# Work between the expert passes as a pipeline of up to four chunks, with a reworked phase and norm computation

### Which function is being tuned?

```python
x = x + 0.5 * _L1_ffn_ref(_layernorm(x), ...)      # pass 0
x = x + _L1_attn_ref(_layernorm(x), ...)
x = x + 0.5 * _L1_ffn_ref(_layernorm(x), ...)      # pass 1
x = x + 0.5 * _L2_ffn_ref(_layernorm(x), ...)      # pass 2
x = x + _L2_attn_ref(_layernorm(x), ...)
x = x + 0.5 * _L2_ffn_ref(_layernorm(x), ...)      # pass 3
...
# in _L1_attn_ref
phi = x5 * theta
cos_b, sin_b = (jnp.cos(phi), jnp.sin(phi))
poly = w[0] + w[1] * x5 - w[2] * jnp.square(x5)
...
num_re, num_im, den = jnp.split(jnp.cumsum(merged, axis=1), 3, axis=-1)
inv_den = 1.0 / jnp.maximum(den, jnp.float32(0.0001))
re = (num_re * inv_den).reshape(b, l, K, H * M)
im = (num_im * inv_den).reshape(b, l, K, H * M)
mean_sq = (jnp.sum(jnp.square(re), -1) + jnp.sum(jnp.square(im), -1)) / (2.0 * H * M)
rs = jax.lax.rsqrt(mean_sq[..., None] + 1e-05)
y = re * rs * norm_scale[:H * M] @ W_re + im * rs * norm_scale[H * M:] @ W_im
return y.reshape(b, l, D) * x_gate @ out_proj_w
# in _L1_ffn_ref
logits = (xf @ Wr + br) / TAU
top_val, top_idx = jax.lax.top_k(logits, 2)
```

### What does the change do?

The work of a chunk becomes a list of stages (combine and front, back, first half of the routing, second half), and at each step of the pass every stage runs for a different chunk, all merged into one order. Pass 1 has four stages, pass 3 three, pass 2 three (one of them only the combine), pass 0 two, with the folds in the first half of the routing. The two halves of the routing get PSUM banks of their own; the second half reuses two banks for both halves of the shared network, one after the other. In back1 the phase m+1 is made before the products of phase m are formed; the angle is taken in turns, with its remainder exact after two instructions and a subtraction, so that six VectorE instructions become three. The division by den is dropped: its square is added to the sum of squares before the root, which ScalarE makes. Table loads of ScalarE are asked for by hand in more places.

```diff
-A1_BACK = ("phi0 range0 - sin0 re0 im0 square0 phi1 range1 - y0 q0 sin1 re1 im1 square1 phi2 range2 - y1 q1".split()
-           + "sin2 re2 im2 square2 phi3 range3 - y2 q2 sin3 re3 im3 square3 - y3 q3 inv t - rs f - out add".split())
+A1_BACK = ("phi0 range0 sin0 phi1 range1 sin1 re0 im0 square0 y0 q0 phi2 range2 sin2 re1 im1 square1 y1 q1".split()
+           + "phi3 range3 sin3 re2 im2 square2 y2 q2 inv re3 im3 square3 y3 q3 t rs f out add".split())
 A2 = NORM_PARTS + "kv kv_copy et et_copy ew ew_copy m m_copy out add".split()
-ROUTE_CHUNK = ("center square var rstd norm trh rows logits lt top1 top2 gexp sh v0 v1 weights sd rank shared pos".split())
+ROUTE_A_PARTS = "center square var rstd norm trh rows logits lt".split()
+ROUTE_B_PARTS = "sh0 top1 v0 sh1 top2 v1 gexp sd rank weights shared pos".split()
...
+RA_BANK, RB_BANK = 2, 4
...
 def chunk_parts(f, c):
 
-    front, back = [], []
+    stages = []
     if f > 0:
-        front += [("combine", f - 1, c, k) for k in ("sum", "acc")]
+        front = [("combine", f - 1, c, k) for k in ("sum", "acc")]
+        front += [("front1", f, c, k) for k in A1_FRONT] if f == 1 else []
+        front += [("mix2", f, c, k) for k in A2] if f == 3 else []
+        stages.append(front)
     if f == 1:
-        front += [("front1", f, c, k) for k in A1_FRONT]
-        back += [("back1", f, c, k) for k in A1_BACK]
-    if f == 3:
-        front += [("mix2", f, c, k) for k in A2]
+        stages.append([("back1", f, c, k) for k in A1_BACK])
     if f < len(FFNS):
-        back += [("route", f, c, k) for k in ROUTE_CHUNK]
-    return front, back
+        folds = range(c * FOLDS // B, (c + 1) * FOLDS // B) if f == 0 else ()
+        stages.append(merged([("routeA", f, c, k) for k in ROUTE_A_PARTS], [("fold", 0, i, "") for i in folds]))
+        stages.append([("routeB", f, c, k) for k in ROUTE_B_PARTS])
+    return stages
 
 
 def middle_parts():
 
     out = []
     for f in range(len(FFNS) + 1):
-        for c in range(-1, B):
-            front = chunk_parts(f, c + 1)[0] if c + 1 < B else []
-            folds = [("fold", 0, i, "") for i in range(c * FOLDS // B, (c + 1) * FOLDS // B)] if f == 0 and c >= 0 else []
-            out += merged(front, chunk_parts(f, c)[1] if c >= 0 else [], folds)
+        chunks = [chunk_parts(f, c) for c in range(B)]
+        depth = len(chunks[0])
+        for step in range(B + depth - 1):
+            out += merged(*[chunks[step - k][k] for k in range(depth) if 0 <= step - k < B])
         if f < len(FFNS):
...
-                        after(route_steps[1], f * B + c - 1, "row1")
+                        after(d, c - 1, "add")
...
-                        after(route_steps[2], f * B + c - 1, "rb")
+                        after(d, c - 1, "t")
...
-                if part == "sh":
-                    if c == 0:
-                        pe.wait_ge({1: s_w1, 2: s_w2}[layer], 16)
+
+            def route_b(f, c, part):
+                n, layer = f * B + c, FFNS[f]
+                p, a, d = routeB_steps
+                e = EXPERTS[layer]
+                h = H[:, (c % 2) * T:(c % 2 + 1) * T]
+                if part in ("sh0", "sh1"):
+                    j = int(part[2])
+                    if j == 0:
+                        after(routeA_steps[2], n, "h")
+                        if c == 0:
+                            pe.wait_ge({1: s_w1, 2: s_w2}[layer], 16)
+                        else:
+                            after(d, n - 1, "rb")
                     else:
-                        after(d, n - 1, "shared")
-                    for j in range(2):
-                        mm(PS[:, 2 + 2 * j, :], shared_weights(layer, "sg", j), h, start=True, stop=True)\
-                            .then_inc(p.mark(f"g{j}"), 1)
-                        mm(PS[:, 3 + 2 * j, :], shared_weights(layer, "su", j), h, start=True, stop=True)\
-                            .then_inc(p.mark(f"u{j}"), 1)
+                        after(a, n, "act0")
+                    mm(PS[:, RB_BANK, :], shared_weights(layer, "sg", j), h, start=True, stop=True)\
+                        .then_inc(p.mark(f"g{j}"), 1)
+                    if j == 1:
+                        after(d, n, "v0")
+                    mm(PS[:, RB_BANK + 1, :], shared_weights(layer, "su", j), h, start=True, stop=True)\
+                        .then_inc(p.mark(f"u{j}"), 1)
...
                     after(d, c, "g3")
+                    nc.scalar.preload_act_table_set(SILU_SET)
                     run(sg, sg, ACT.Silu).then_inc(a.mark("sg"), 1)
                     after(d, c, "cl1")
+                    nc.scalar.preload_act_table_set(NORM_SET)
                     run(M1T["p"], M1T["p"], ACT.Exp).then_inc(a.mark("p"), 1)
 
             def back1(f, c, part):
@@ -1248,12 +1279,14 @@
                 if part[:-1] == "sin":
                     m = int(part[-1])
 
+                    odd = "_" if m % 2 else ""
+                    r, cos, sin = M1T["r" + odd], M1T["cos" + odd], M1T["sin" + odd]
                     after(d, c, f"r{m}")
-                    run(M1T["abs"], M1T["r"], ACT.Abs).then_inc(a.mark(f"abs{m}"), 1)
-                    run(M1T["sin"], M1T["r"], ACT.Sin).then_inc(a.mark(f"sin{m}"), 1)
+                    nc.scalar.preload_act_table_set(SILU_SET)
+                    run(cos, r, ACT.Abs).then_inc(a.mark(f"abs{m}"), 1)
+                    run(sin, r, ACT.Sin, scale=-TURN).then_inc(a.mark(f"sin{m}"), 1)
                     after(a, c, f"abs{m}")
-                    run(M1T["cos"], M1T["abs"], ACT.Sin, scale=-1.0, bias=epsc[:, 2:3])\
-                        .then_inc(a.mark(f"cos{m}"), 1)
+                    run(cos, cos, ACT.Sin, scale=-TURN, bias=epsc[:, 2:3]).then_inc(a.mark(f"cos{m}"), 1)
...
+                if part == "inv":
+                    after(d, c, "dmax")
+                    run(M1T["d2"], M1T["dm"], ACT.Square, scale=(2 * H1 * M1 * LN_EPS) ** 0.5).then_inc(a.mark("d2"), 1)
                 if part == "rs":
                     nc.scalar.preload_act_table_set(NORM_SET)
                     after(d, c, "t")
-                    run(M1T["t"], M1T["t"], ACT.Ln, scale=1.0 / (2 * H1 * M1), bias=eps).then_inc(a.mark("lnq"), 1)
+                    run(M1T["t"], M1T["t"], ACT.Ln, scale=1.0 / (2 * H1 * M1)).then_inc(a.mark("lnq"), 1)
...
+            def route_b(f, c, part):
+                n, layer = f * B + c, FFNS[f]
+                p, a, d = routeB_steps
                 if part == "gexp":
                     after(d, n, "diff")
+                    nc.scalar.preload_act_table_set(NORM_SET)
                     run(tcol[:, 5, :], tcol[:, 4, :], ACT.Exp).then_inc(a.mark("gexp"), 1)
-                if part == "sh":
...
                     if part[:-1] == "phi":
 
-                        ts(f"phi{m}", phi, xv, smallc("a1_theta", m), None, ALU.mult)
-                        need(f"phi{m}")
-                        ts(f"q{m}", k, phi, INV_2PI, ROUND, ALU.mult, ALU.add)
-                        need(f"q{m}")
-                        ts(f"k{m}", k, k, ROUND, None, ALU.subtract)
+                        if m:
+                            need(f"r{m - 1}")
+                        ts(f"u{m}", u, xv, smallc("a1_theta", m), None, ALU.mult)
+                        need(f"u{m}")
+                        ts(f"k{m}", k, u, ROUND, None, ALU.add)
                     if part[:-1] == "range":
                         need(f"k{m}")
-                        stt(f"r1_{m}", phi, k, -TWO_PI_HI, phi, ALU.mult, ALU.add)
-                        need(f"r1_{m}")
-                        stt(f"r2_{m}", phi, k, -TWO_PI_LO, phi, ALU.mult, ALU.add)
-                        need(f"r2_{m}")
-                        ts(f"r{m}", M1T["r"], phi, PI_IN, -PI_IN, ALU.min, ALU.max)
+                        stt(f"r{m}", M1T["r_" if m % 2 else "r"], k, -ROUND, u, ALU.add, ALU.subtract)
                     for z, turn in (("re", "cos"), ("im", "sin")):
                         if part[:-1] == z:
                             after(a, c, f"cos{m}")
-                            tt(f"{z}{m}", M1T[z], pwp, M1T[turn], ALU.mult)
+                            tt(f"{z}{m}", M1T[z], pwp, M1T[turn + ("_" if m % 2 else "")], ALU.mult)
                             need(f"{z}{m}")
                             if m:
                                 after(p, c, f"y{z}{m - 1}")
+                                after(a, c, f"sq{z}{m - 1}")
                             v.tensor_tensor_scan(M1T[f"n{z}"], ones[:, :], M1T[z], 0.0, ALU.mult, ALU.add)\
                                 .then_inc(d.mark(f"n{z}{m}"), 1)
                 if part == "inv":
 
-                    ts("dmax", M1T["inv2"], den, 1e-4, None, ALU.max)
-                    need("dmax")
-                    v.reciprocal(M1T["inv"], M1T["inv2"]).then_inc(d.mark("inv"), 1)
-                    need("inv")
-                    tt("i2", M1T["inv2"], M1T["inv"], M1T["inv"], ALU.mult)
+                    ts("dmax", M1T["dm"], den, 1e-4, None, ALU.max)
```

(128 more changed lines are left out.)

47 lines of the change are left out of this document (18 added, 29 removed), and 4 rows, old and new, of the table ROUTE.

### What does the profiler show before the change?

How to read it: one execution, slowest core, us unless ns; L and a number is a source line. 1 busy time by engine, 2 the same in 40 slices (tenths; PEclk the granted TensorE clock), 3 DMA queues, 4 the chain that set the end, 5 groups by cost and what they waited for, 6 DMA issues and landing times.

```text
span 3571.7 us, 38786 instructions
## 1 busy us (share of the span) xinstructions
PE 2738.0 (77%) x9058; PEld 1391.5 (39%) x9058; DVE 1972.4 (55%) x4270; ACT 1590.5 (45%) x2549; POOL 537.9 (15%) x553
## 2 busy tenths in 40 slices
PE   6997776799886995555565698769877797956659
PEld 2342222244333772222221376447644475412223
DVE  5666888676333336667777433443233333667756
ACT  3445666344232443444443244434344342456743
POOL 0000000000133330101100233343322331000000
PEclk9998888899877997677677799889988899976679
DMA  9100000000000110000000211211110112000000
GB/s 399 53 0 0 0 0 0 0 0 0 8 23 30 50 47 24 12 12 19 12 6 6 81 50 58 72 42 53 51 41 26 45 54 65 0 0 0 0 0 23
DMA packets 82631, 121.85 MB, mean 34 GB/s; under 512 B 16045, under 2 KB 69833, under 8 KB 80292
## 3 DMA queue, kind: packets, MB, share of 16 engines
q1 hardware_dynamic: 64932, 85.76, 7.3%
q0 software_dynamic: 17536, 34.13, 2.9%
HBM read 57.68 MB, written 64.50 MB: 34 GB/s over the span
## 4 chain that ended last, share of the span: by engine, by line
PE 45%; DVE 16%; ACT 12%; issue 5%; DMA 2%; POOL 1%; SPq 0%; DVEq 0%; ACTq 0%; POOLq 0%
PE PS L992 11%; PE PS L1011 5%; DVE MT L1649 3%; PE PS L1000 3%; PE PS L705 3%; PE PS L713 2%; ACT L1136 2%; DVE WB L1658 2%; PE PS L721 2%; PE PS L931 2%; PE PS L978 2%; DVE MT L1808 1%; PE PS L940 1%; PE PS L933 1%; PE PS L909 1%
## 5 line engine op out<-in xcount | busy, mean ns | idle before, releaser
L1452 POOL DMA_INDIRECT hs_scratch<-rows,posi x256 | 250.1, 977 | 1923.8 <-ACT fin L1131 1168.8
L2013 DVE TENSOR_TENSOR hm<-ge,PS 128x384 f32<-128x384 f32 (+1 forms) x292 | 157.0, 538 | 392.2 <-ACT ge L1328 326.2
L1459 POOL DMA_INDIRECT y_scratch<-yv,yi x292 | 283.9, 972 | 523.8 <-DVE yi L2024 514.7
L992 PE MATMUL PS<-WA,hT 128*128 x600 | 223.5, 496 | 1.0 <-ACT hT L1323 1.0
L1170 ACT ACTIVATE actb<-PS,SM 128x512 f32<-128x512 f32 x144 | 99.0, 687 | 260.0 <-PE PS L705 203.2
L992 PE MATMUL PS<-WB,hT 128*128 x568 | 207.8, 489 | 2.1 <-ACT hT L1323 0.8
L1333 ACT ACTIVATE hmT<-PS 128x384 f32<-128x384 f32 x292 | 143.4, 491 | 138.5 <-PE PS L1000 138.5
L1328 ACT ACTIVATE ge<-PS 128x384 f32<-128x384 f32 (+1 forms) x292 | 139.7, 478 | 135.8 <-PE PS L992 135.5
L2022 DVE TENSOR_SCALAR yv<-PS,got 128x128 f32<-128x128 f32 x292 | 102.3, 350 | 146.2 <-PE PS L1016 83.8
L1323 ACT ACTIVATE hT<-PS 128x128 f32<-128x128 f32 x292 | 81.0, 278 | 217.3 <-PE PS L978 217.3
L852 PE MATMUL PS<-MT,SM 128*128 128x512 f32 x128 | 101.5, 909 | 99.1 <-DVE MT L1808 99.1
(11 more groups left out here) (379 smaller groups left out, 5648.1 us busy)
## 6 DMA issues: line engine op xcount, KB each, us to landing
hs_scratch<-WA SPq DMA_DIRECT2D x12, 2112.0 KB, 41.6
got<-hs_scratch SPq DMA_DIRECT2D x292, 66.0 KB, 1.8
back<-y_scratch SPq DMA_DIRECT2D x32, 512.0 KB, 4.0
WA<-in_w SPq DMA_DIRECT2D x1, 7296.0 KB, 20.3
WB<-in_w SPq DMA_DIRECT2D x1, 4736.0 KB, 13.7
y_scratch<-yv,yi POOLq DMA_INDIRECT x292, 2.2
hs_scratch<-rows,posi POOLq DMA_INDIRECT x256, 2.3
bias<-bias_scratch SPq DMA_DIRECT2D x150, 0.8 KB
```

Source lines behind the costliest of these rows:

```text
L992: last = mm(out, hT[:, odd, :], w[:, bass.ds(e * (2 * fw) + k * fw, fw)], start=True, stop=True)
L1452: pool.indirect_dma_start(hs_d[:, :], bass.IndirectOffsetOnAxis(ap=posi[:, c % 2, t, k:k + 1], axis=0), rows[:, c % 2, k, t, :], None).the ...
L1459: pool.indirect_dma_start(y_d[:, :], bass.IndirectOffsetOnAxis(ap=yi[:, g % SENT:g % SENT + 1], axis=0), yv[:, g % SENT, :], None, bounds_ ...
L2013: v.tensor_tensor(hm[:, odd, 0:fw], ge[:, odd, 0:fw], PS[:, 2 + odd, 0:fw], ALU.mult)\
```

### How long did it take before?

| what | value |
|---|---|
| median of 3 runs | 3576.89 us (3576.09 to 3580.89) |
| profiled execution, its own time | 3573.57 us |
| span of the profiled execution | 3571.7 us |
| PE (TensorE matmul) busy | 2738.0 us, 77% |
| DVE (VectorE) busy | 1972.4 us, 55% |
| ACT (ScalarE) busy | 1590.5 us, 45% |
| POOL (GpSimd) busy | 537.9 us, 15% |
| mean granted clock of PE | 0.856 |

### Faster or slower?

The kernel now needs 5.9% less time.

The changed kernel takes 3365.12 us (median of 3 runs, 3363.08 to 3371.47) against 3576.89 us; the ratio is 0.9409, 95% interval 0.9387 to 0.9432. The profiled execution has a span of 3361.3 us; PE is busy 2656.3 us (79%), DVE 1877.0 (56%), ACT 1663.7 (49%), at a mean granted clock of 0.882.

The account below looks back on a forecast made before the run. Pass 1 was taken as latency-bound with VectorE's work as floor, pass 0 as PE-bound once split. Savings of 188, 31, 22 and 10 us sum to 251: 3577 - 251 = 3326, predicted 3325 us, range 3255 to 3410 (8 in 10).

Parts of the forecast that it names:

- 32 were to be gained: Passes 2 and 3: savings of 10 us in pass 2 and 22 us in pass 3.
- the 85%: Pass 1: VectorE's busy share of a full step with four chunks in flight, hence a step of 53 us.
- the factor of 1.8: Pass 1: six filling and draining steps estimated at 1.8 times the first chunk's 113 us alone, 206 us.
- The 188 forecast: Pass 1: saving of 188 us, from 659 to 471 us, with five full steps and six that fill and drain.
- Nine full steps: Pass 0: nine steps of about 17 us, PE-bound after splitting a chunk in halves, 153 us instead of 184.
- 31 us forecast: Pass 0: saving of 31 us, 153 us instead of 184.
- a gain of 10 us: Pass 2: saving put at 10 us, with no working given.
- a gain of 22: Pass 3: saving of 22 us, a chunk near 21 us instead of 25.3, held there by the serial mixer.
- two extra steps: Pass 3: two added steps costing about 12 us, set against the shorter chunk time.
- The rival: Pass 1: four merged stages block each other, eleven steps of 65 us, 715 in all, kernel 3633 us; slower 0.03.

### Why was the prediction right in its time, and where its terms were off?

The forecast was 3325 us, from 3255 to 3410; the measured time is 3365 us, 212 less than before where 251 were forecast. Two of its terms missed, in opposite directions: pass 0 gained 19.5 us more than forecast, while passes 2 and 3 became 19 us longer where 32 were to be gained. That the first makes up for a part of the second is luck.

**The main cause.** Of the 210 us by which the span fell, 180 come from pass 1 (the chunk pass with the mixer of layer 1), which goes from 678 to 498 us, and 50 from pass 0; passes 2 and 3 give back 19. In pass 1 three things do it, each measured by undoing it alone: with the arithmetic of before put back (six DVE instructions per phase, a reciprocal and its products) the pass took 587 us, so the shorter arithmetic is worth 89 us; with each phase made after the products of the one before, 539 us, so making it ahead is worth 41; with two stages instead of four, 550 us, so the deeper pipeline is worth 52. Together 182, near the 180 measured. They were never undone together, but the kernel with two stages, which keeps the other two, gains 128 in pass 1, near their 130. On the whole kernel the deeper pipeline matters less, since the split of the routing into two stages costs passes 2 and 3 what it gains elsewhere: with two stages as before and all the rest of the change it took 3382 us, so that 195 of the 212 us (3577 - 3382) come without further stages.

**Pass 1: right in its numbers, and in its mechanism but for one part.** The prediction said that the chunk waits for latency, that 10.9 us of DVE work go and 45 stay, that a full step is 53 us with DVE 85% busy, and that the pass falls from 659 to 471. Measured: a step of 51.9 us with DVE busy 44.0 of it, 85%; and for the pass, without the 29.5 us from the last chunk's first row to the first tile's result, 468.7 us. With the old arithmetic put back DVE worked 55.1 us and the step took 63.1: what DVE does there counts in full. Five full steps of 52.6 us leave 206 us of the 468.7 for the six that fill and drain, as forecast. But the 85% and the factor of 1.8 behind these 206 us had no row under them; that both came out is luck. And the filled holes were put down to four chunks in flight alone. Making each phase ahead, which the prediction doesn't price, has a part in it: without it DVE waited 7.6 us per step for the cosine with four chunks in flight, and the step took 57.6 us. The 188 forecast became 180 because the pass of before ended sooner than seven full periods: its last one was 68.8 us, not 78. The Trainium skill, "VectorE: DVE Perf Modes", section "Rules for kernel authors", advises to minimise the count of operations of chained DVE work. These traces agree, with 0.43 us for each tensor_scalar and 0.69 for each scalar_tensor_tensor saved.

**Pass 0: the step right, the count of steps off.** The prediction expected that splitting the routing in two makes PE the limit, with a step of 17 us; 17.1 were measured, with PE busy 15.3 of it. That lies below the 18.2 us that PE needed per chunk before, and the prediction doesn't say how PE would become faster. It did, with a higher granted clock: PE was busy 15.3 us per chunk at 0.90, where the same work had taken 19.0 at 0.78. In each step PE still waited 1.8 us for a norm. Nine full steps were charged against eight periods of before, and 31 us forecast, where 50 were gained: the first rows left at 955.3 us, as before at 955.0, so that filling cost nothing, and the last period was 12.4. Of the 50 us, 35 were there in the kernel with two stages too. What did this (the new order inside the routing and of the folds, its PSUM banks or its table loads) no run separates.

**Passes 2 and 3: wrong, and this is the step that failed.** The prediction gave pass 2 a gain of 10 us, without working, and pass 3 a gain of 22: a step near 21 us instead of 25.3, less about 12 for two extra steps. Instead they became 15.5 and 3.6 us longer. With the routing of these passes in one stage, and all else changed, they took 159.6 and 224.3 us, 8 and 23.5 less than before; so the split, which was to bring the gain, takes 24 and 27 away. That the unsplit gains lie near the forecast 10 and 22 (its period in pass 3 is 21.3 us) is chance, since they come from another order than the one forecast.

In pass 2 the split, in which the first half of one chunk's routing runs beside the second half of the chunk before, lengthens the step: 17.1 us against 13.8 unsplit. The trace shows a loop across the two chunks: the second half's first matmul waits for the chunk before and holds up the next chunk's norm, which stands behind it in PE's queue; the norm's root then waits behind the second half's activation and a table load of 1.28 us in ACT's. PE idles 4.7 us per step against 2.5, and its matmuls take 12.4 instead of 11.3 us, at a granted clock of 0.90 against 1.00. Moving the second half two places later in the order gave steps of 13.2 us, but every second one then waited for a row buffer, and pass 2 took 173.8 us. So the places in the order are shown to be a part of the loss in pass 2; the rest is read from the trace alone.

In pass 3 the loss is most of all the added step: the first rows left 77 us after the tile pass, against 57 before and 53 unsplit, and a step of 23.9 us, against 25.3 before and 21.3 unsplit, doesn't win that back. Why the step stayed so long there is open.

The Trainium skill, "PSUM — Partial Sum Buffer", section "Engine vs sequencer instructions", says that the queues of ScalarE, VectorE and GpSimd are strict FIFO and that matmuls start in program order. The loop in the trace is what that means for a merged order. The Trainium skill, "ScalarE: Activation LUTs", section "What ACT_TABLE_LOAD costs", gives 1283 ns for a load and 2.66 us for a switch with a drain. The load agrees, but in the step of pass 2 it began 0.01 us after the activation before it had ended and the next started 0.02 us after the load, so that no drain shows.

**The rival** for a slower kernel was that four stages in one order block each other, so that each of pass 1's eleven steps takes 65 us. It did not come there: in a full step of pass 1 DVE waited 6.4 us for other engines, 3.2 each for a norm and a root, beside 44 us of work. Its mechanism came in pass 2, where the prediction didn't look for it.

### What carries over to other kernels?

Running stages of several chunks in one merged order paid here where one engine has work enough to fill the step (pass 1: DVE 85% busy); where every engine waits for a good part of the step (pass 2: DVE busy 7.7 of 17.1 us, PE 12.4), two chains in strict queues made each other wait, and one after the other was faster. First shorten the work of the busiest engine and make ahead what another engine needs time for: with the number of stages as before this gave 128 of pass 1's 180 us here. Test the parts of such a change pass by pass: leaving the split out of two passes makes this kernel 3315 us.

### What did the runs show of the hardware that was not expected?

The waits of the split cost twice, as waits and as clock. After PE had waited 1.5 us in pass 2, a pair of 128x512 matmuls took 2.03 us, and the same pair later in that step 1.02. The granted clock was 0.51 in the first stretch and 1.00 in the second, the two levels of 1.2 and 2.4 GHz (columns: us, PE, PEld, DVE, ACT, POOL, PEclk, DMA, GB/s):

```profile
2067.73:2071.20 3.47, 3.47 (x4) 1.47 (x5) 0.74 (x4) 0.60 (x1) 2.27 (x3) 0.51 0.09 32
2071.20:2076.60 5.40, 5.40 (x25) 3.12 (x23) 2.05 (x9) 1.40 (x3) 4.18 (x5) 1.00 0.36 90
```

Pass 3 was granted 0.77 of the full clock when split, with PE busy 178.7 us, and 0.87 unsplit, with 158.9:

```profile
2350.20:2601.60 251.40, 178.68 (x656) 103.55 (x657) 80.33 (x306) 107.02 (x164) 62.79 (x66) 0.77 0.12 37
2327.40:2551.70 224.30, 158.90 (x657) 88.63 (x658) 81.43 (x306) 105.62 (x164) 62.83 (x66) 0.87 0.14 41
```

The same instructions of pass 2 took 183 us in the changed kernel and 194 in the one with three stages in pass 1, at 0.80 and 0.74, although the two programs differ only in pass 1:

```profile
1994.70:2177.90 183.20, 114.95 (x448) 65.67 (x449) 70.20 (x291) 70.89 (x100) 63.13 (x66) 0.80 0.19 59
2001.70:2195.00 193.30, 124.39 (x447) 70.37 (x448) 69.98 (x291) 70.92 (x99) 62.96 (x65) 0.74 0.18 56
```

Two more kernels with this pass 2 took 183.8 us (old arithmetic) and 186.5 (phases not ahead). So a change of 10 us in such a pass is not read as an effect without the clock beside it.
